# Two transformer layers on one core: the next batch's splits move between the feed forward's products, and second-layer maxima move ahead of first-layer ones

### What is the reference?

```python
xn = _layernorm(x)
x = x + _L0_attn_ref(xn, w_qkv, w_out) + _L0_ffn_ref(xn, router_w, router_b, we_gate, we_up, we_down)
xn = _layernorm(x)
x = x + _L1_attn_ref(xn, Wq, bq, Wk, bk, Wv, bv, Wo, bo, Wks, bks) + _L1_ffn_ref(xn, w_gate, w_up, w_down)
# _L0_attn_ref: softmax over all earlier keys; _L1_attn_ref: for each query the top 64 of its
# earlier keys by key_scores = x @ Wks + bks; _L1_ffn_ref: silu(gate) * up, rounded to FP4, w_down
return x
```

### What does the change do?

In `schedule`, after `moe0`: three second-layer maxima tiles stand ahead of the second of the two first-layer tiles that led before, two of them ahead of the first, and the seventh second-layer score tile is made ahead of `negate1`, its maximum taken behind `turn_maxima1`. In the three turns with both layers, `splitn` is taken apart: the queries' split stands between the feed forward's products 0 and 1, the keys' between 1 and 2, and the rest follows. TensorE's first exponential tile waits for the queries' split alone, its second for the keys'. GpSimd adds `x1b` once `ahead` is done, no longer once `mask_gq` is.

```diff
--- before.py
+++ after.py
@@ -177,14 +177,18 @@
             maxima0(max0_by_half[2 * e + half])
             maxima1(MAX1_BY_HALF[2 * e + half])
     add("moe0")
-    maxima0(MAX0_LEAD)
-    maxima1(6 - sum(MAX1_BY_HALF))
-    add(("negate1", 0))
+    maxima1(2)
+    maxima0(1)
+    maxima1(1)
+    maxima0(MAX0_LEAD - 1)
+    maxima1(3 - sum(MAX1_BY_HALF))
+    ahead = next(tiles1)
+    add(("score1", ahead), ("negate1", 0))
     maxima0(MAX0_NEGATE)
-    add(("turn_maxima1", 0))
-    for count in MAX0_TURN:
+    add(("turn_maxima1", 0), ("max1", ahead))
+    for n, count in enumerate(MAX0_TURN):
         maxima0(count)
-        maxima1(1)
+        maxima1(1 if n else 0)
 
     for n, (t, g) in enumerate(EXP_TILES1):
         maxima1(MAX1_BY_EXP[n])
@@ -226,11 +230,13 @@
     add("negate0", ("ffn_in1", 0), "turn_maxima0")
     if first:
         add("split_qn", "keysn", "split_kn")
-    add(("ffn_in1", 1), ("ffn_mul1", 0), ("ffn_in1", 2), ("ffn_mul1", 1), ("ffn_in1", 3), ("ffn_mul1", 2))
+    add(("ffn_in1", 1), ("ffn_mul1", 0))
     if not first:
-        add("splitn")
-    add(("ffn_mul1", 3))
-    add("routen")
+        add("split_qn")
+    add(("ffn_in1", 2), ("ffn_mul1", 1))
+    if not first:
+        add("split_kn")
+    add(("ffn_in1", 3), ("ffn_mul1", 2), ("ffn_mul1", 3), "routen")
 
     for g in range(4):
         s = NB * g
@@ -949,7 +955,9 @@
                         pe.wait_ge(neg_stacked[0], at(neg_stacked[0], b, 48))
                         pe.wait_ge(max_done[0], at(max_done[0], b, MAXIMA0))
                         if following is not None and j is not None:
-                            pe.wait_ge(k_split[0], at(k_split[0], following, 1))
+                            pe.wait_ge(q_split[0], at(q_split[0], following, 1))
+                    elif n == 1 and following is not None and j is not None:
+                        pe.wait_ge(k_split[0], at(k_split[0], following, 1))
                     elif n == 2 and j is not None:
                         pe.wait_ge(hf_ready, at(hf_ready, j, NB))
                     elif n >= 4:
@@ -2100,7 +2108,7 @@
                     if name == "moments0":
                         deviation(b, 1)
                     elif name == "ranks1":
-                        pool.wait_ge(maskB_ready, at(maskB_ready, b, 1))
+                        pool.wait_ge(ahead_ready, at(ahead_ready, b, NB))
                         pool.wait_ge(x1_ready, at(x1_ready, b, 1))
                         if b:
                             pool.wait_ge(stored, at(stored, b - 1, 16))
```

### What does the profiler show before the change?

How to read it: one execution, slowest core, us unless ns; L and a number is a source line. 1 busy time by engine, 2 the same in 40 slices (tenths; PEclk the granted TensorE clock), 3 DMA queues, 4 the chain that set the end, 5 groups by cost and what they waited for, 6 DMA issues and landing times.

```text
span 609.1 us, 11686 instructions
## 1 busy us (share of the span) xinstructions
PE 524.1 (86%) x4469; PEld 349.6 (57%) x4469; DVE 452.9 (74%) x1166; ACT 271.2 (45%) x514; POOL 115.3 (19%) x212
## 2 busy tenths in 40 slices
PE   4898887988788889998688989998878989686897
PEld 2787334766456634777456624786555724445565
DVE  4798896677876687787886688777888475588881
ACT  4322694431134578543134469543034369431063
POOL 3520362000020056000030037200030036200000
PEclk9999698998899979999999979999899989978899
DMA  6530111024000012114000011204200000005000
GB/s 199 160 58 1 57 53 52 2 79 125 2 4 2 4 59 77 40 42 144 20 1 4 3 54 54 69 2 129 57 3 3 3 4 2 18 26 159 3 3 18
DMA packets 20518, 27.31 MB, mean 45 GB/s; under 512 B 3312, under 2 KB 19184, under 8 KB 19312
## 3 DMA queue, kind: packets, MB, share of 16 engines
q1 hardware_dynamic: 18880, 25.80, 14.1%
q10 hardware_dynamic: 1584, 0.79, 0.4%
HBM read 18.25 MB, written 7.93 MB: 43 GB/s over the span
## 4 chain that ended last, share of the span: by engine, by line
PE 57%; DVE 22%; issue 11%; ACT 6%; DMA 2%; POOL 1%; SPq 1%; DVEq 0%; ACTq 0%; POOLq 0%
PE o_ps L979 6%; PE gu_ps L882 5%; PE scores L960 5%; DVE negm L1626 4%; DVE negm L1549 3%; PE y_ps L903 3%; PE gu_ps L777 3%; PE scores L1102 3%; PE scores L1119 3%; PE scores L936 3%; PE scores L1107 2%; PE o_ps L777 2%; ACT probs L1929 2%; PE o_ps L1148 2%; DMA qs<-negT 2%
## 5 line engine op out<-in xcount | busy, mean ns | idle before, releaser
L2091 POOL TENSOR_SCALAR_AFFINE_SELECT probs<-probs 128x128 f32<-128x128 f32 (+2 forms) x176 | 71.5, 415 | 158.3 <-ACT probs L1892 153.3
L1892 ACT ACTIVATE probs<-scores 128x512 f32<-128x512 f32 (+1 forms) x176 | 84.5, 573 | 18.9 <-PE scores L960 18.7
L1549 DVE TENSOR_REDUCE negm<-scores 128x1 f32<-128x512 f32 (+3 forms) x113 | 68.4, 642 | 18.9 <-PE scores L938 17.8
L1929 ACT ACTIVATE probs<-scores 128x1024 f32<-128x1024 f32 x44 | 44.7, 1024 | 73.4 <-PE scores L1123 64.4
L1626 DVE TENSOR_REDUCE negm<-scores 128x4 f32<-128x768 f32 (+1 forms) x56 | 54.3, 992 | 10.0 <-PE scores L1107 8.9
L882 PE MATMUL gu_ps<-wgu,xnT 128*128 128x256 f32 x224 | 58.8, 388 | 1.2 <-issue 1.2
L960 PE MATMUL scores<-qs,ks 99*128 99x512 bf16 (+3 forms) x256 | 51.2, 331 | 8.5 <-DVE kparts L1458 5.5
L979 PE MATMUL o_ps<-probs,vaug 128*16 128x128 f32 (+3 forms) x512 | 49.4, 475 | 3.2 <-ACT oraw L1828 2.9
L1877 ACT ACTIVATE sg<-gu_ps 128x256 f32<-128x256 f32 x56 | 21.5, 385 | 65.7 <-PE gu_ps L882 62.8
L960 PEld LDWEIGHTS scores<-qs,ks 99*128 99x128 bf16 x256 | 23.4, 104 | 38.4 <-ACT probs L1892 23.2
L1539 DVE SCALAR_TENSOR_TENSOR hb<-sg,wtok,gu_ps 128x128 f32<-128x128 f32 x112 | 33.7, 344 | 15.5 <-ACT sg L1877 10.1
(11 more groups left out here) (269 smaller groups left out, 1080.8 us busy)
## 6 DMA issues: line engine op xcount, KB each, us to landing
dq<-qparts SPq DMA_DIRECT2D x8, 384.0 KB, 2.5
dk<-kparts SPq DMA_DIRECT2D x4, 528.0 KB, 2.9
ks<-dk SPq DMA_DIRECT2D x4, 528.0 KB
dk<-kparts SPq DMA_DIRECT2D x4, 384.0 KB, 2.5
qs<-dq SPq DMA_DIRECT2D x8, 192.0 KB
qs<-dq SPq DMA_DIRECT2D x12, 128.0 KB
ks<-dk SPq DMA_DIRECT2D x8, 192.0 KB
qs<-dq SPq DMA_DIRECT2D x4, 384.0 KB
```

Source lines behind the costliest of these rows:

```text
L1549: nc.vector.tensor_reduce(negm[0][:, qb, heads[0]:heads[0] + k], src, AX.X, ALU.max, negate=True).then_inc(max_done[0], 1)
L1892: nc.scalar.activation(half_probs(n)[:, 0:w], score_banks[n % 4][:, 0:w], ACT.Exp, scale=SCALE).then_inc(exp_done[0], 1)
L1929: nc.scalar.activation(probs[n % RING][:, :], scores[score_tiles1(last_turn).index(("exp1", n)) % 2][:, :], ACT.Exp, scale=SCALE).then_inc ...
L2091: nc.gpsimd.affine_select(diagonal, diagonal, [[0, len(heads)], [1, P]], ALU.is_ge, 0.0, base=0, channel_multiplier=-1).then_inc(later_zer ...
```

### How long did it take before?

| what | value |
|---|---|
| median of 3 runs | 615.11 us (614.78 to 616.66) |
| the profiled execution, its own time | 610.82 us |
| its span, first to last instruction | 609.1 us |
| mean granted TensorE clock | 0.949 |
| PE busy | 524.1 us (86%) |
| DVE busy | 452.9 us (74%) |
| ACT busy | 271.2 us (45%) |
| POOL busy | 115.3 us (19%) |
| chain that ended last | PE 57%, DVE 22%, issue 11%, ACT 6%, DMA 2%, POOL 1% |

### Faster or slower?

Run time went down by 1.6%.

The changed kernel took 604.68 us (median of 4 runs, 604.04 to 606.93) against 614.94 us (4 runs, 612.58 to 616.66). The ratio is 0.9842 with the interval 0.9801 to 0.9884, which is 7 to 12 us.

A forecast was written before the change was run, and what follows sets the result against it. The prediction took VectorE to hold two stretches of each turn; about 4.3 us from the splits and about 3 us around the sum of the experts, less a little lost to later waits, gave 608.3 us, range 605.5 to 611.5.

The forecast's parts named there:

- the splits: Before the first layer's exponentials: half the splits fill VectorE's 1.94 us wait; first exponential 2.14 us earlier, turns 1-2, about 4.3 us.
- GpSimd's addition: Around the sum of the experts: moved earlier, it ends VectorE's 0.52 us idle time for it.
- the tiles' order: Second-layer tiles scored ahead end VectorE's 0.19 us idle, fill tenths behind negated maxima; with the addition 0.7 to 1.3 us a turn.
- named only as a risk: Way to a slower kernel: the second-layer tile, now ahead, waits for its stacked keys; 617 us; slower by over 0.3%, chance 0.04.
- the clock, counted only as a risk: Way to a slower kernel: shifted order drops TensorE's granted clock in other stretches; 617 us; slower by over 0.3%, chance 0.04.
- The term for the maxima: Around the sum of the experts and behind the negated maxima: 0.7 to 1.3 us in each of three turns, about 3 us.

### Why was the prediction right in its parts and too small in its sum?

The prediction was 608.3 us, 6.8 us less than the 615.11 then known; measured were 604.68 us against 614.94, and 602.93 against 614.78 in a second series. Its range ended at 605.5.

**The main cause.** The change gains in two separate places. From the last masks of the second layer to its second negated maxima, three turns together went from 93.29 to 85.79 us, by 7.5; from the first layer's negated maxima to the first exponential, two turns went from 18.83 to 14.50, by 4.3. Together that is 11.8 us, and all else in these turns moved by 0.3. Of the 7.5 us, the largest part, 3.9 us, is TensorE's granted clock.

**Right: the splits.** The prediction put half of the split into VectorE's wait for the activations and let the first exponential start when ScalarE's table is loaded, 2.14 us earlier in each of two turns, 4.3 us in all. With the splits changed alone that stage went from 9.52 and 9.31 us to 7.26 and 7.25, 4.3 us in all, and not at all in the third turn (7.22 and 7.23), which has no following batch. The exponentials' stages behind it, which the change does not touch, sum to 94.1 us before and to 93.6 and 94.6 in the two traces after, in three turns, so at most 0.5 us of the gain was given back there.

**Right: GpSimd's addition.** It had held the sum of the experts. With the addition alone moved, the stage before that sum fell from 2.72, 2.67 and 2.66 us to 2.06, 2.07 and 2.06: 1.9 us.

**About right: the tiles' order.** The prediction gave addition and order together 0.7 to 1.3 us a turn. At the same full clock the order of the maxima brought 87.57 to 85.79 us, 1.8, two thirds of it behind the first negated maxima, where the tile scored ahead is ready at once (18.78 became 18.39 us in each turn). With the 1.9 us of the addition that is 3.6 us where about 3 were forecast. The order has a limit that was named only as a risk: in turn 2 the first second-layer tile now waits 0.89 us for its stacked keys, and VectorE 0.60 us for that tile.

**The step that failed: the clock, counted only as a risk.** The term for the maxima was "about 3 us" and measured 7.5. The sum was made of VectorE's idle times; TensorE's stood beside them, 1.92 us for the sum of the experts and 1.75 us for the negated maxima, and got no term. But the granted clock over that stretch was 0.89, 0.94 and 0.94 of full speed before, with part of it at the lower level of 1.2 GHz, against 1.00 three times after. The price: with only the addition moved and the clock up in all three turns the stretch took 87.57 us; of its 5.72 us below the 93.29, the wait gives 1.86, and 3.86 is the clock. The stages show it one by one. First the kernel before: from the sum of the experts to the first negated maxima in turns 1 to 3, then from there to the second in turns 1 to 3. Below it the same two stages, turn 1, with only the addition moved (a row is the stretch, its length, each engine's busy time and instructions, and behind POOL the granted clock):

```profile
147.51:157.18 9.67, 7.34 (x48) 4.42 (x48) 7.94 (x9) 0.00 (x0) 0.00 (x0) 0.82 0.09 28
290.93:299.29 8.36, 5.82 (x48) 3.54 (x48) 7.85 (x10) 0.00 (x0) 0.00 (x0) 1.00 0.12 33
432.85:441.90 9.05, 7.19 (x48) 4.33 (x48) 8.05 (x10) 0.00 (x0) 0.00 (x0) 0.81 0.01 2
157.18:177.25 20.07, 16.88 (x158) 10.77 (x158) 16.03 (x26) 6.24 (x7) 4.66 (x2) 0.91 0.01 2
299.29:318.61 19.32, 16.78 (x158) 10.74 (x158) 16.09 (x27) 6.24 (x7) 4.66 (x2) 0.91 0.01 2
441.90:460.67 18.77, 15.40 (x158) 9.85 (x158) 15.91 (x26) 6.24 (x7) 4.67 (x2) 1.00 0.01 2
```

```profile
150.91:159.26 8.35, 5.82 (x48) 3.54 (x48) 7.84 (x11) 0.00 (x0) 0.00 (x0) 1.00 0.11 32
159.26:178.04 18.78, 15.41 (x158) 9.85 (x158) 15.91 (x26) 6.24 (x7) 4.66 (x2) 1.00 0.01 2
```

Where the clock stayed at 1.00 before, the stages are as long as with the addition moved, within 0.01 us; where it fell, they are 1.32, 0.70, 1.29 and 0.54 us longer, 3.85 in all. Without the clock the gains are 4.3 us at the exponentials and 3.6 in the maxima, 7.9 where 7.3 were forecast. The prediction did speak of the clock, but as the way to a slower kernel; it was the part that made it faster than forecast. The change shortened TensorE's waits together with VectorE's, and the clock went up with it.

**How far the cause of the falls is shown.** In the two traces with both of TensorE's waits as before (the kernel before, and the one with the splits alone), the clock fell in this stretch in six turns of six. With the addition moved and the order kept, waits of 1.31 and 1.75 us, it fell in one of six. In the four traces with the new order, with or without the other edits, the second wait is 0.89 us and the first at most 1.63, and it fell in none of twelve. The nine falls of those seven turns begin between 0.2 us before and 1.5 us after the end of one of the two waits, three at the first and six at the second. With the order alone changed the addition came late and VectorE waited as before, so a late addition does not by itself bring the falls. But the waits were never changed without changing the order or the addition as well, so that they cause the falls is argued from these counts and places, not shown by itself. The Trainium skill, "TensorE: Matmul & The Clock Gate", section "HAM oscillation — how this bites in real kernels", tells of waits that recur with every step and bring the lower clock back each time; the six turns of six agree with that, though its waits, for a DMA, are longer than the 1.75 to 1.98 us here. Which of the two waits counts for more wasn't separated.

**What stays open.** In time, the parts come out larger than the whole: 7.7 us for the splits alone, 9.0 for order and addition, 11.9 for both in the same series. The intervals (5 to 11, 6 to 11 and 10 to 17 us) allow the 4.3, 7.5 and 11.8 us of the stages for the last two, but not for the splits, whose 7.7 us has at least 1 us that its stage does not show. Executions differ where nothing was edited: the first turn's negated maxima came at 61.3 to 61.4 us in four traces and at 65.1 to 65.3 in four others (the kernel with only the addition moved shows both), and the last turn took 82.7 to 86.4 us, the longest with the most time at the lower clock. Turns 1 to 3 leave both out: 423.5 us before, 417.7 with the splits alone, 416.2 with order and addition, 412.1 and 413.5 with both. These gains, 5.8, 7.3 and 11.5 or 10.0 us, come nearer to adding up. Of the 5.8 us, 4.3 are the splits' own stage and 1.5 the exponentials behind it, where in that trace the clock fell in one turn and not in three; whether the splits' move brings that was not isolated.

### What carries over to other kernels?

Where the engine that limits a stretch waits, look at TensorE's idle time there and at the granted clock of the stretch that follows: here the clock that fell at such waits cost 3.9 us in three turns. Moving one addition shortened the stage with the wait by 1.9 us and the whole stretch by 5.7, since the clock no longer fell in that trace. Before summing a gain, list the granted clock of the stage in each repetition; where it is under full speed in all of them and the change shortens TensorE's waits, give the faster side that room. And compare stage by stage: here the two profiled spans differed by 3.9 us, the edited turns by 11.5.

### What did the runs show that was not expected?

One fall of the clock, in an otherwise equal turn, made the stretch 30.33 us long where it took 29.18 and 29.19; the four falls of the kernel before cost 0.54 to 1.32 us each. TensorE fell to the lower clock in a stretch whose two longest waits were 1.98 and 1.75 us. With the tiles scored in another order, and the late addition and VectorE's wait for it kept, the clock stayed at 1.00 over that stretch in the three turns of the one trace, and the kernel took 604.26 us against 613.12, ratio 0.9886.
